# Values in runs of four key tiles and a normalisation by 32x32 transposes, in a transformer layer on eight cores

### What is the reference?

```python
def attn(x, Wq, Wk, Wv, Wo, bo, rel_emb):      # 16 heads of 8
    q, k, v = heads(x @ Wq), heads(x @ Wk), heads(x @ Wv)
    dist = clip(abs(r[None, :] - r[:, None]), 0, 16)
    scores = einsum('bhqd,bhkd->bhqk', q, k) * rel_emb[dist]
    scores = where(causal, -inf, scores)
    p = softmax(scores / sqrt(8), axis=-1)
    return merge(einsum('bhqk,bhkd->bhqd', p, v)) @ Wo + bo

x = x + 0.5 * ffn(layernorm(x))                # 8 experts, the best 2 per row
x = x + attn(layernorm(x))
x = x + 0.5 * ffn(layernorm(x))
return x                                       # (4, 1024, 128), float32
```

### Which lines change?

The values are no longer issued one unit after each score, but after every fourth score, up to the unit two before it, so in runs of four; the buffers of exponentials go from four to six. The matmuls N and N2 and ScalarE's NX go away. Instead VectorE transposes the copied sums in blocks of 32x32, inverts the sums, which then stand in one column of each block, multiplies, and transposes back.

```diff
-        cs, rexp = part_of_shared(2, CHUNK), part_of_shared(CHUNK)
+        cs, turned = part_of_shared(2, CHUNK), part_of_shared(CHUNK)
-        PT = sb("PT", [P, RING, 4, P])
+        PT_RING = 6
+        PT = sb("PT", [P, PT_RING, 4, P])
...
-                        pe_event(pe, ("N", "N2")[e], LAST_BLOCK)
...
-                        act_event(act, "NX", LAST_BLOCK)
...
-                            dve_event(dve, ("ND", "N2D")[e], LAST_BLOCK)
+                        if (c, e) == (0, 0):
+                            dve_event(dve, "ND", LAST_BLOCK)
...
-        PV_LAG = 3
+        PV_LAG, PV_BATCH = 2, 4
...
             def unit():
                 i = ready.pop(0)
                 ev.append(("S", i))
                 units_done += 1
-                if i >= PV_LAG:
-                    values(i - PV_LAG)
+                if units_done % PV_BATCH == 0:
+                    values_before(units_done - PV_LAG)
+
+            def values_before(last):
+                nonlocal values_done
+                while values_done < last:
+                    values(values_done)
+                    values_done += 1
...
-                        small.extend((k + 2 * m + 1, step, w) for m, step in enumerate(("N", "N2", "O")))
+                        small.extend((k + 2 * m + 1, step, w) for m, step in enumerate(("N", "O")))
...
-                    for i in range(len(UNITS) - PV_LAG, len(UNITS)):
-                        values(i)
+                    values_before(len(UNITS))
...
+        def normalise(dve, i):
+            blocks = turned.rearrange("p (c r) -> p c r", r=32)
+            dve.wait_ge(a["cs_ready"], i + 1)
+            yield from gap(dve, dve.transpose(turned, cs[:, i % 2, :]))
+            yield from gap(dve, dve.reciprocal(rec[:], blocks[:, :, HD]))
+            yield from gap(dve, dve.tensor_tensor(blocks[:, :, 0:HD], blocks[:, :, 0:HD],
+                                                  rec[:].unsqueeze(2).to_broadcast([P, 4 * QS, HD]), ALU.mult))
+            if i:
+                dve.wait_ge(a["o_full"], i)
+            dve.transpose(ctxn, turned).then_inc(a["ctxn_ready"], 1)
...
             elif kind == "ND":
-                dve.wait_ge(a["den_full"], i + 1)
-                if i:
-                    dve.wait_ge(a["rexp_ready"], i)
-                dve.reciprocal(rec[:], bank[block_bank(i)][:, 0:4 * QS]).then_inc(a["rec_ready"], 1)
-            elif kind == "N2D":
-                dve.wait_ge(a["rb_full"], i + 1)
-                if i:
-                    dve.wait_ge(a["o_full"], i)
-                dve.tensor_tensor(ctxn[:], bank[block_bank(i)], cs[:, i % 2, :], ALU.mult).then_inc(a["ctxn_ready"], 1)
+                finish(normalise(dve, i))
```

### What does the profiler show before the change?

One profiled execution on the slowest core, in us unless ns is written; L12 is line 12 of the kernel. 1 busy time (PEld: TensorE's weight loads), 2 busy tenths in 40 slices (PEclk: granted clock), 3 DMA queues, 4 the chain that ended last, 5 costly groups with the idle time before them and its releaser, 6 DMA issues.

```text
span 309.0 us, 7756 instructions; the slowest of 8 cores (304.3 to 309.0 us)
## 1 busy us (share of the span) xinstructions
PE 269.1 (87%) x3010; PEld 191.8 (62%) x3010; DVE 226.8 (73%) x680; ACT 195.7 (63%) x359; POOL 105.7 (34%) x125
## 2 busy tenths in 40 slices
PE   0599998879998899957689998999999999698795
PEld 0277676567685666723456565665666688597694
DVE  4247999979869979997866687769687047758675
ACT  2249997457999799544544445545656676375682
POOL 6322020000022015655999744332333033133441
PEclk9999999979999999995999999999999999799999
DMA  7993000000000000000000000000000000000000
GB/s 141 243 297 123 1 3 2 0 2 1 2 2 0 3 0 2 3 0 0 1 2 3 2 0 3 2 2 1 2 2 2 2 3 0 3 0 2 19 2 17
DMA packets 3219, 6.94 MB, mean 22 GB/s; under 512 B 240, under 2 KB 1904, under 8 KB 3184
## 3 DMA queue, kind: packets, MB, share of 16 engines
q1 hardware_dynamic: 3184, 6.45, 7.7%
HBM read 6.19 MB, written 0.26 MB: 21 GB/s over the span
## 4 chain that ended last, share of the span: by engine, by line
PE 43%; DVE 28%; ACT 14%; issue 6%; DMA 4%; POOL 3%; SPq 1%; ACTq 0%; DVEq 0%; POOLq 0%
PE PS L1185 8%; DVE mid_lo L671 7%; ACT shared L568 7%; ACT mid_hi L571 5%; PE PS L1167 4%; DMA stage_km<-w 4%; DVE X L681 3%; PE PS L1170 3%; PE PS L1141 3%; PE PS L459 2%; PE PS L462 2%; PE PS L461 2%; PE PS L443 2%; PE PS L445 2%; PE PS L444 2%
## 5 line engine op out<-in xcount | busy, mean ns | idle before, releaser
L568 ACT ACTIVATE shared<-PS,par 128x512 f32<-128x512 f32 (+1 forms) x128 | 72.3, 590 | 13.6 <-PE PS L445 10.5
L459 PE MATMUL PS<-weights,mid_hi 128*128 128x128 bf16 x384 | 68.4, 222 | 11.0 <-DVE mid_lo L671 6.0
L1233 ACT ACTIVATE PT<-PS 128x512 f32<-128x512 f32 x80 | 47.7, 598 | 44.6 <-PE PS L1167 22.1
L462 PE MATMUL PS<-weights,mid_lo 128*128 128x128 bf16 x384 | 68.4, 222 | 0.0
L461 PE MATMUL PS<-weights,mid_hi 128*128 128x128 bf16 x384 | 68.4, 222 | 0.0
L671 DVE TENSOR_TENSOR mid_lo<-shared,mid_hi 128x512 bf16<-128x512 f32 x80 | 59.3, 753 | 10.4 <-ACT mid_hi L571 9.7
L459 PEld LDWEIGHTS PS<-weights,mid_hi 128*128 128x128 bf16 x384 | 38.1, 99 | 15.8 <-issue 9.2
L571 ACT ACTIVATE mid_hi<-PS,par 128x512 bf16<-128x512 f32 x64 | 46.0, 718 | 0.0
L443 PE MATMUL PS<-t_hi,weights 128*128 128x512 bf16 (+1 forms) x128 | 42.6, 332 | 0.1
L444 PE MATMUL PS<-t_lo,weights 128*128 128x512 bf16 (+1 forms) x128 | 42.2, 330 | 0.0
L445 PE MATMUL PS<-t_hi,weights 128*128 128x512 bf16 (+1 forms) x128 | 42.1, 329 | 0.0
(11 more groups left out here) (147 smaller groups left out, 473.5 us busy)
## 6 DMA issues: line engine op xcount, KB each, us to landing
stage_km<-w SPq DMA_DIRECT2D x8, 512.0 KB, 13.1
par<-p SPq DMA_DIRECT2D x1, 904.5 KB, 12.4
X<-x SPq DMA_DIRECT2D x2, 256.0 KB, 7.4
c<-k SPq DMA_DIRECT2D x1, 297.0 KB, 5.0
out<-X SPq DMA_DIRECT2D x2, 128.0 KB, 1.9
par<-p SPq DMA_DIRECT2D x1, 236.5 KB, 5.2
```

Source lines behind the costliest of these rows:

```text
L459: pe.matmul(o, m_h, w2_hi[:, e, ht, :], start=(ht == 0 and t == 0), stop=False, skip_group_check=True)
L462: ins = pe.matmul(o, m_l, w2_hi[:, e, ht, :], start=False, stop=(ht == HT - 1), skip_group_check=True)
L568: act.activation(units_of(n, c, q, ht, ht + 1)[:, 0, :], bank[ht][:, 0:width], ACT.Relu, bias=b1[:, HT * e + ht:HT * e + ht + 1]).then_inc ...
L1233: act.activation(PT[:, i % RING, :, :], bank[4 + i % 2].rearrange("p (j q) -> p j q", j=4), ACT.Exp).then_inc(a["exp_done"], 1)
```

### How long did it take before?

| | |
|---|---|
| time, median of 3 runs | 310.5 us (310.39 to 310.76) |
| profiled execution | 310.81 us |
| its span, slowest core | 309.0 us (cores 304.3 to 309.0) |
| PE, matmul | 269.1 us busy, 87% of the span |
| DVE, VectorE | 226.8 us, 73% |
| ACT, ScalarE | 195.7 us, 63% |
| POOL, GpSimd | 105.7 us, 34% |
| TensorE clock granted | 0.97 to 0.98 on every core |

### Did it help?

The kernel now needs 1.4% more time.

The changed kernel takes 314.76 us (median of 4 runs, 313.45 to 315.48) against 310.54 us before: ratio 1.0137, 95% interval 1.011 to 1.0163. It is slower by 4.2 us. Further down, one execution each of the runs of four alone (320.3 us), of the normalisation alone (328.65 us) and of the kernel before (326.93 us) fell in a slower state of the chip; the medians hold them, the ratios do not.

What follows compares the result with a forecast made beforehand. It took TensorE to bound the attention stage: about 12 us off TensorE (4.7 and 1.3 from normalisation, 6.5 from batching), a little over half arriving, 7 us, after VectorE's extra work and 1 us given back; 303.5 us, between 299 and 308.5.

Steps and rivals of the forecast that it cites:

- Time taken off TensorE shortens the attention, since it is busy 24.32 of 25 us.: Attention stage, 200 to 225 us: less TensorE work should shorten the stage until VectorE becomes the limit.
- about 12 us were promised: TensorE's saving: 4.7 us from three blocks' normalisation, about 1.3 us from the fourth, 6.5 us from batching values.
- not 7: Expected net gain in time: 7 us, a little over half of TensorE's 12 us.
- VectorE gets an estimated 1.0 us more per block, and at 74% busy has some 13 us of slack.: Attention stage: two VectorE passes per block replace one of 690 ns; slack of perhaps 13 us, broken up by waits.
- At the end ScalarE runs dry behind a run of values; 1 us is given back.: End of attention: exponentials go two score banks deep, a 1.2 us run of values starves ScalarE; costs 1 us.
- The way to slower that was named: VectorE held up in order keeps score banks full, TensorE idles some 2 us per block net: about 314 us; slower 0.11.
- Its other half, the maxima's matmul held up behind four values: Same slower case: VectorE also held up behind the maxima's matmul, which can now stand behind four values.

Runs made afterwards that it cites:

- the runs of four alone: Kernel before, with values in runs of four and six buffers of exponentials, old normalisation kept: 310.55 us, ratio 0.9998.
- the normalisation alone: Changed kernel, but values again issued one unit at a time, three units behind; normalisation by transposes on VectorE, six buffers: 311.87 us, ratio 1.0034.

### Why was the prediction wrong?

**The cause.** The prediction was 303.5 us, the kernel took 314.76. VectorE works in order, and the changed list puts the third block's normalisation (1.96 us) and rounds of the routing for the second feed-forward (about 1.1 us each) between its last reads of attention scores, where TensorE has little other work. TensorE stopped there for 1.57 and 2.95 us on every core, and then ran for 6.8 us at the lower of its two clock levels, at which a run of four values took 1.87 us instead of 1.01. With only that block's normalisation, the product with Wo behind it and the routing issued a few steps later, and no other edit, the kernel took 309.78 us, 0.9966 of the kernel before: the loss of 4.2 us is the order, not the work. With the routing alone moved it took 311.21 us (1.0009), with the normalisation and its product alone moved 312.72 us (1.0044).

**"Time taken off TensorE shortens the attention, since it is busy 24.32 of 25 us."** This step failed. The sizes were about right: about 12 us were promised, and TensorE's busy time in 100 us of attention fell from 94.29 to 82.44. But with the values in runs of four and the old normalisation, which takes 10.8 us off TensorE's values, the kernel took 310.55 us, 0.9998 of before. There the 61st of the attention's 80 exponentials came 2.6 us earlier for 8.0 us of values saved, and from there to the last one nothing was won, even on cores whose clock did not fall (18.5 us for 18.0). And with all parts of the change in the better order the last exponential came 2.7 us earlier, not 7. A busy share near one did not show that TensorE set the pace: a single product with values was busy for 0.36 us where one in a run of four took 0.25 us, and the difference turned into waiting. In the kernel after, TensorE's waits from 150 to 250 us are for GpSimd's part behind the maxima (6.9 us), for VectorE's reads (6.1 us) and for ScalarE (4.4 us).

**"VectorE gets an estimated 1.0 us more per block, and at 74% busy has some 13 us of slack."** The 1.0 us was right, the use of the average was not. A normalisation takes 1.96 us where the reciprocal and the product took 0.25 + 0.69 us. But the 74% came from 200 to 225 us alone, which leave 6.5 us (over which time the 13 us hold was not said); from 225 to 235 us VectorE was 85% busy before (8.50 of 10 us on the slowest core) and 95% after. The slack lay elsewhere.

**What the prediction did not read at all: the list of events.** One list sets the order of all engines, in steps, one for each half of a piece of the scores with queries in rows. Dropping N2, the transposition on TensorE, makes a block's sequence two steps long instead of three. All that hangs on it comes earlier: the list as each kernel builds it has the routing begin in step 45 before and in step 42 after; the third normalisation had its reciprocal in step 47 and its product in step 49, behind the last read of scores, and stands whole in step 44 after, among the last heavy stages. The diff shows the reason, as the tuple that shrinks from three names to two.

**"At the end ScalarE runs dry behind a run of values; 1 us is given back."** No such loss showed: from the 65th exponential to the last the kernel before takes 13.0 us, the runs of four alone 12.4 and the changed kernel 11.1.

**The way to slower that was named** (VectorE held up in order behind the normalisation, TensorE idle some 2 us per block, 314 us) was the right mechanism, with a chance of 0.11. It did not come evenly in each block: the first block's normalisation stopped TensorE for 1.83 us, the second's for no more than 0.5, and at the 61st exponential, with both done, the changed kernel was still 2.2 us ahead; the loss came at the third. That the named 314 us lie near the measured 314.76 is in part luck. Its other half, the maxima's matmul held up behind four values, did not lose the time by itself: the runs of four with the old normalisation took 0.9998 of the kernel before.

**What stays open.** In the profiled executions the last exponential is 2.0 us later in the median of the cores (2.9 us in the mean), while the time rose by 4.2 us. The slowest cores lost more: on the two that had run at the lower clock behind the first block's normalisation as well, the last exponential came 3.9 and 4.2 us after the median of the kernel before. Some 0.5 us more in the mean lies in the second feed-forward, where three cores have a longer stretch at the low clock. The rest is not placed: the stretch ahead of the attention, which the change does not touch, differs by up to 6 us between cores of one execution. How the loss near the end divides between the two stops and the low clock behind them was not separated. Why the normalisation alone, with values one unit at a time, cost only 1.1 us (311.87 us, 1.0034), with the same work on VectorE near the end, was read from its trace and list and not tested: there the matmul of the late maxima stands behind the next scores, so that TensorE had something to do in between.

### What carries over to other kernels?

Before an engine is relieved, see who else can speed up: an engine that is 97% busy with short alternating matmuls may still not set the pace. Where one list orders all engines, a step that is dropped moves everything behind it; write out the list before and after, and look at what the in-order engine now does between two hand-overs that another engine waits for. The slack of an engine is read in the few microseconds where the new work lands, not over the stage.

### What did the runs show of the hardware?

A stop of TensorE can cost more than its length. The 1.57 and 2.95 us of waiting were followed by 6.8 us at 1.2 instead of 2.4 GHz on all eight cores (granted clock 0.83 from 222 to 242 us), and on the chain of waits a run of four values and O took 1.87 and 2.00 us for 1.01 and 1.09. The length of a stop alone did not decide whether a core fell. With the third block's normalisation moved, stops of 1.57 and 1.00 us were followed by 3.4 us at the lower clock on six of eight cores; with the runs of four alone, one of 1.77 us on four; with normalisation and routing both moved, one of 1.59 us on one; a stop of 1.28 us on two with the normalisation alone, and on none with the routing moved. Where only some cores of a run fell, those 3.4 us made their way from the 61st to the last exponential 0.1 to 1.6 us longer.

Work for VectorE with two inputs in SBUF can stand still beside GpSimd. A product of 128x128 float32 with both inputs in SBUF took 0.29 us alone, but 2.02 us where GpSimd's addition of 128x1024, out of SBUF too, began 0.02 us before it and ran 1.89 us. The Trainium skill, "SBUF — State Buffer", section "SBUF: two separate sides", says that VectorE and GpSimd share one pair of ports as an exclusive lock, taken for a whole instruction, and that a VectorE instruction with two SBUF inputs takes it too, against a GpSimd instruction that reads SBUF. The trace agrees: 1.89 us of waiting and 0.29 us of work are 2.18 us, and 2.02 us were measured, a little less. On the slowest core of each of the eight kernels, every VectorE instruction with two SBUF inputs that began during this addition ended 0.01 to 0.28 us after it (one of the routing took 1.59 us in the changed kernel, one 1.24 us with the runs of four alone), while a transposition and a reciprocal, with one input, kept their 0.71 and 0.25 us beside it.

Of four products with values in a row, each takes 0.25 us (1.01 us for the run); issued between scores of another type, each took 0.36 us.
